# Separate waits for the parts of k, pairs written out, and another setup order in a four-stage attention and FFN kernel

## The diff under test

VectorE's one-row operation waits for the first two of ScalarE's operations on k, the first product for the third, and the second product for the fourth; before, all three waited for the fourth. In the FFN and the last stage the loop over pairs 2 to 5 is replaced by straight code with constants. In the setup of the FFN stage TensorE's first gates wait for one part of the weight corrections in place of all five, the rest is waited for at output tile 2 and at the first correction, and the order of the setup operations on ScalarE and VectorE is another.

```diff
-                    dve.wait_ge(k_sb, f + 1)
+                    dve.wait_ge(k_part, 3 * f + 2)
                     dve.scalar_tensor_tensor(kf[s][0:1, 0, :], vl2[s][0:1, :], L / 2.0, by[0:1, 0, :], ALU.mult, ALU.add).then_inc(dc_ok, 1)
                     if least(f, 1):
                         dve.wait_ge(p_sum, 2 * f)
                     dve.wait_ge(dc_ok, f + 1)
-                    products(bx[:], kf[s], pq, p_mul)
+                    dve.wait_ge(k_part, 3 * f + 3)
+                    dve.tensor_tensor(pq[:, 0:2, :], bx[:], kf[s][:, 0:2, :], ALU.mult).then_inc(p_mul, 1)
+                    dve.wait_ge(k_sb, f + 1)
+                    dve.tensor_tensor(pq[:, 2:4, :], bx[:], kf[s][:, 1:3, :], ALU.mult).then_inc(p_mul, 1)
...
# pairs() of the FFN stage; in the last stage the same
-            pair(0, 0, 0)
-            pair(1, 1, 0)
-            if NPAIR > 4:
-                with eng.Fori(1, NPAIR // 2 - 1) as it:
-                    pair(2 * it, 0, it)
-                    pair(2 * it + 1, 1, it)
-            if NPAIR > 2:
-                pair(NPAIR - 2, 0, NPAIR // 2 - 1)
-                pair(NPAIR - 1, 1, NPAIR // 2 - 1)
+            for i in range(NPAIR):
+                pair(i, i % 2, i // 2)
...
# FFN stage, TensorE: main, correct (tile 0), gates
                 if o >= RING or not first(i):
                     pe.wait_ge(x2_ok, OT * i + o - RING + 1)
+                elif o == 2:
+                    pe.wait_ge(aug_ok, OT // OG)
...
                         pe.wait_ge(s_hi, 2 * (OT // OG))
+                        pe.wait_ge(aug_ok, OT // OG + 1)
                         pe.wait_ge(aug_hi, 2)
...
                     pe.wait_ge(g_lo, 1)
-                    pe.wait_ge(aug_ok, OT // OG + 1)
+                    pe.wait_ge(aug_ok, 1)
...
# FFN stage, ScalarE's setup
-            for om in (1, 2):
-                mask_first(0, om)
-                mask_second(0, om)
+            mask_first(0, 1)
+            mask_second(0, 1)
             gates(0)
+            mask_first(0, 2)
+            mask_second(0, 2)
+            deviation2(0)
             mask_slope(0, GT)
             mask_second(0, GT)
-            deviation2(0)
+            corrections(0)
             mask_first(0, GT + 1)
             mask_second(0, GT + 1)
-            corrections(0)
...
# FFN stage, VectorE's setup
             moments(0, 1)
+            variance2(0)
+            first_guess(0, 1)
+            tokens(0, 0)
+            mask_second(0, GT)
             mask_step(0, 0, 0, GT)
-            first_guess(0, 1)
-            mask_second(0, GT)
-            variance2(0)
-            tokens(0, 0)
             mask_first(0, GT + 1)
             mask_step(0, 0, 0, GT + 1)
```

## The computation

```python
x = x + autocorrelation(layernorm(x), ctx, ctx)   # per column: fft(q) * conj(fft(k)), ifft,
                                                  # top 11 lags, softmax, weighted shifts of v
x = x + lora_ffn(layernorm(x), W, b, A, B, ...)   # x @ W.T + b + the low-rank part of the chosen rank
x = x + channel_attention(layernorm(x), ctx, ...) # mask: the top 60% of the channels of ctx,
                                                  # mean and max of both sets, conv, sigmoid gates
x = x + experts(x, router_weight, ...)            # softmax, top 8 of 64, bias mix
```

## Where the time went without the edit

| | before |
|---|---|
| median of 3 runs | 3401.5 us (3396.3 to 3411.59) |
| profiled execution | 3404.98 us, span 3403.3 us, granted clock 0.955 |
| PE busy | 3051.6 us (90%) |
| DVE busy | 2730.5 us (80%) |
| ACT busy | 2249.8 us (66%) |
| POOL busy | 1586.0 us (47%) |
| instructions | 48962 |
| instruction queues | 1.69 and 1.43 MB |

### Profiler output for the unedited kernel

One profiled execution on the slowest core, in us unless ns is written; L12 is line 12 of the kernel. 1 busy time (PEld: TensorE's weight loads), 2 busy tenths in 40 slices (PEclk: granted clock), 3 DMA queues, 4 the chain that ended last, 5 costly groups with the idle time before them and its releaser, 6 DMA issues. The chain is left out here.

```text
span 3403.3 us, 48962 instructions
## 1 busy us (share of the span) xinstructions
PE 3051.6 (90%) x12866; PEld 1623.7 (48%) x12866; DVE 2730.5 (80%) x7110; ACT 2249.8 (66%) x5928; POOL 1586.0 (47%) x1164
## 2 busy tenths in 40 slices
PE   3999999999999986999999999989999999278887
PEld 1666666666666663444444444434444444223332
DVE  1999999999999994667968788786878878677775
ACT  6787888887878743655756657575666755475561
POOL 3898989899989872012112112211212120045465
PEclk8999999999999997999999999999999999589887
DMA  5555555555565414354736547463644645625452
GB/s 186 154 179 183 153 177 155 176 156 177 175 175 162 134 63 161 112 166 128 198 107 163 162 152 187 124 196 109 170 163 152 180 125 125 196 80 197 185 210 99
DMA packets 273905, 531.79 MB, mean 156 GB/s; under 512 B 34566, under 2 KB 134665, under 8 KB 250905
## 3 DMA queue, kind: packets, MB, share of 16 engines
q1 hardware_dynamic: 244380, 421.67, 40.3%
q10 hardware_dynamic: 18240, 71.34, 8.0%
q0 software_dynamic: 11008, 35.66, 3.1%
HBM read 400.57 MB, written 128.02 MB: 155 GB/s over the span
## 5 line engine op out<-in xcount | busy, mean ns | idle before, releaser
L1019 PE MATMUL acc<-xh,wq 128*128 128x512 f16 x4096 | 1209.0, 382 | 65.2 <-DVE xr L1677 22.0
L1019 PE MATMUL acc<-xl,wq 128*128 128x512 f16 x2048 | 759.9, 381 | 0.5 <-issue 0.5
L1244 ACT ACTIVATE unused<-c_first,minus_guess 128x256 bf16<-128x256 f32 x1024 | 505.2, 494 | 302.8 <-DVE minus_guess L1551 232.3
L1019 PEld LDWEIGHTS acc<-xh,wq 128*128 128x128 f16 x4096 | 400.0, 99 | 557.5 <-issue 47.3
L948 POOL DMA_DIRECT2D c_first<-ctx_pairs x120 | 66.4, 554 | 894.6 <-DVE mk L1602 880.2
L1019 PEld LDWEIGHTS acc<-xl,wq 128*128 128x128 f16 x2048 | 201.1, 98 | 244.1 <-issue 4.7
L423 PEld LDWEIGHTS bu<-m_iz,zf 128*128 128x128 f32 x2048 | 282.4, 193 | 51.7 <-issue 37.7
L423 PE MATMUL bu<-m_iz,zf 128*128 128x128 f32 (+2 forms) x2048 | 296.9, 304 | 6.5 <-POOL zf L272 6.5
L442 PE MATMUL bx<-m_ic,pf 128*128 128x256 f32 x1024 | 240.1, 388 | 10.8 <-POOL pf L336 10.8
L442 PEld LDWEIGHTS bx<-m_ic,pf 128*128 128x128 f32 x1024 | 192.5, 193 | 40.2 <-POOL pf L336 11.6
L1226 ACT ACTIVATE unread<-cf 128x256 bf16<-128x256 f32 x256 | 106.1, 414 | 138.6 <-DVE feat_pair L1650 98.3
(11 more groups left out here) (337 smaller groups left out, 7048.3 us busy)
## 6 DMA issues: line engine op xcount, KB each, us to landing
wq<-w_split SPq DMA_DIRECT2D x512, 256.0 KB, 3.2
x_first<-x SPq DMA_DIRECT2D x16, 2048.0 KB, 7.7
c_first<-ctx SPq DMA_DIRECT2D x64, 512.0 KB, 7.0
xt<-xT SPq DMA_DIRECT2D x64, 512.0 KB
x_pairs<-xo SPq DMA_DIRECT2D x64, 512.0 KB, 3.3
c_first<-ctx_pairs POOLq DMA_DIRECT2D x128, 256.0 KB, 4.5
x<-xn_pairs SPq DMA_DIRECT2D x32, 1024.0 KB, 6.5
out_pairs<-ost SPq DMA_DIRECT2D x32, 1024.0 KB, 4.8
```

Of the source, the lines that this page charges most:

```text
L1019: return pe.matmul(acc[b][:], ws[(WQ * o + k // CK) % WR][:, k % CK, a, :], x[:, k, :], start=start, stop=False)
L1244: act.activation(signs[:, u // 2, t] if n == COUNTS - 1 else unused[u % 2][:], ct[k % CR][:, t], ACT.Sign, bias=guess[q % 2][:, u:u + 1], ...
```

## A guess before measuring

The prediction took the attention chunk's loop to run through TensorE, ScalarE and VectorE, with VectorE waiting for k. Its terms, 17 + 3 + 9 = 29 us, took 3401.5 to 3372 us, range 3340 to 3394 us.

## On the chip

New time over old: 0.9951, so close to no change.

| | before | after |
|---|---|---|
| median | 3401.7 us (14 runs, 3385.12 to 3411.59) | 3383.59 us (14 runs, 3373.24 to 3397.53) |
| ratio after / before | | 0.9951, 95% interval 0.9933 to 0.9968 |
| profiled execution | 3404.98 us, span 3403.3 us | 3373.24 us, span 3371.5 us |
| instructions | 48962 | 46441 |

By the ratio the change makes the kernel 17 us faster (0.0049 of 3401.7; the interval is 11 to 23 us); the medians lie 18 us apart.

The account below looks back on a forecast made before the run.

Parts of the forecast that it names:

- 17 us for the wait for k in the attention stage: Attention stage: removing VectorE's wait for the last part of k gives 0.28 us a chunk, 17 us.
- 3 us for the setup of the FFN stage: Second stage's setup: TensorE's 7.5 us wait for an unneeded correction goes, but VectorE paces the first tiles; 3 us credited.
- 9 us for the written-out pairs: Four middle pairs written out: loop ends, 4.6 us of issue gaps and register work go; 9 us, an estimate, mostly unseen.
- the wait of VectorE for the last part of k would go: Attention stage, ahead of the one-row operation: wait of about 0.8 us a chunk goes, two parts being done earlier.
- the exponentials and the copy of the back half would keep part: Attention stage: exponentials end at 1139.73 regardless, leaving about 0.65 us; the back-half path beside sums of squares does not shorten.
- the 48 us at stake: Attention stage: the most that could come back, 0.8 us in each of some 60 chunks; less was expected.
- 0.28 us a chunk: Attention stage: average gain, with one chunk in four at nothing, one at 0.1 and two at 0.3 to 0.65 us.
- The chunk in four with ScalarE's sums of squares: Attention stage: back-half copy ends at 1125.69, just when VectorE starts on it; this chunk in four gains nothing.

## Review

### Why the prediction came out too fast

The forecast was 3372 us, with a range of 3340 to 3394, and 29 us to be gained: 17 us for the wait for k in the attention stage, 3 us for the setup of the FFN stage, 9 us for the written-out pairs. Measured were 3383.59 us and 17 us (11 to 23). The time lies inside the range, since the range is wide; the sum missed. The three parts done alone gave 5, 3 and 8 us, each give or take some 6 us, and 16 in sum. Within that noise they add up, and the term of the attention stage is the one that failed.

**The main cause of the measured outcome.** The gain stopped at 17 us of the forecast 29 because a second loop, through GpSimd, holds the attention chunk at its length. The wait for k all but vanished (61.7 us in 50 waits of the first 1000 us became 24.0 us in 2, both at the start), and yet four attention chunks take 75.59 us after and 75.69 us before. The loop through GpSimd is as long as the one through the wait, and it was not in the sum. It stands in the trace of the kernel before. GpSimd in one chunk there, with its sums for the inverse transforms (L272 and, of the q products, L336) and the weight split of the FFN stage to come (L325):

```profile
1131.61 2.37 POOL L272 TENSOR_TENSOR zf<-prod_e 128x1024 f32<-128x1024 f32 x1 [1.29 <-DVE prod_e L614]
1133.94 2.36 POOL L272 TENSOR_TENSOR zf<-prod_o 128x1024 f32<-128x1024 f32 x1
1136.26 1.26 POOL L298 TENSOR_TENSOR c_first<-x_first 128x512 f32<-128x512 f32 x1
1137.49 1.27 POOL L299 TENSOR_TENSOR c_first<-x_first 128x512 f32<-128x512 f32 x1
1138.73 1.16 POOL L325 TENSOR_TENSOR w_parts<-w_f,w_parts 128x512 f16<-128x512 f32 x1
1139.84 2.51 POOL L336 TENSOR_TENSOR pf<-prod_q 128x512 f32<-128x512 f32 x2
```

and what TensorE did with the sums of L336, the inverse transform of the q products:

```profile
1142.41 3.72 PE L442 MATMUL bx<-m_ic,pf 128*128 128x256 f32 x16
```

From the moment `prod_e` is there GpSimd works without a pause to 1139.84 + 2.51 = 1142.35 us, and TensorE starts on the sums at 1142.41: no slack, though no wait is shown, since TensorE had come late by its own wait for the weights. The loop closes with the L442 of the chunk before, which starts at 1123.64: the second transform of the weights follows on TensorE at 1127.20 and its first half ends at 1129.08, VectorE starts `prod_e` at 1129.12 and ends at 1131.47, and GpSimd starts again at 1131.61, 7.97 us after L442 did. With 10.80 us of GpSimd (1131.61 to 1142.41) that is 18.77 us, the length of the chunk, and no link of it has more than 0.14 us to spare. Once VectorE was quicker, TensorE came to L442 earlier and waited there, 0.60 us in 42 of the chunks, and VectorE in its turn waited 0.3 us for the second transform in 28 of them, against one before. One of these in the kernel after:

```profile
1029.56 1.23 DVE L613 TENSOR_TENSOR prod_e<-by,kf 128x1024 f32<-128x1024 f32 x1 [0.33 <-PE by L389]
```

With GpSimd's two operations in L336 moved ahead of the one in L325 (1.16 us), on top of the separate waits, four chunks fell to 74.63 us and the time by 15 us, to 3382.89 us with nothing else of the change in it. With that move alone they stayed at 75.70 us. And the trace after has a like test in itself: at the end of the stage, where no weight split is left to do, the chunks follow at 18.29 us (1191.88 to 1210.17) instead of 18.76, while in the kernel before, with the wait for k, they stay at 18.77 there. This test is weaker by itself, since ScalarE's share of the weight split and its sums of squares have ended by then too.

The Trainium skill, in "Perfetto Trace Analysis", section "Identifying the Most-Contended Engine", ranks VectorE, ScalarE and GpSimd by occupancy, and has the first of the ranking optimized first. Between 60 and 1260 us VectorE was busy 1120 us, GpSimd 1062 and ScalarE 938 of 1200 before the change, so that order puts GpSimd behind VectorE; the measurement decides otherwise for this change, since the shorter wait of VectorE alone gave 0.1 us in four chunks and GpSimd held the step. The Trainium skill's "GPSIMD Engine Reference", section "Engine selection", says that an elementwise operation with two inputs is about twice as slow there as on VectorE. The trace agrees: 128x512 f32 took 1.27 us on GpSimd (L299) and 0.68 us on VectorE (L706), one of whose inputs lies in PSUM.

**Point by point.**

- That the wait of VectorE for the last part of k would go, since two parts are done earlier: right, 50 waits in the first 1000 us became 2.
- That the exponentials and the copy of the back half would keep part of the 48 us at stake: right, but hidden behind GpSimd. Forecast was 0.28 us a chunk; with GpSimd's order changed too the chunk gained (75.69 - 74.63) / 4 = 0.27 us. The chunk in four with ScalarE's sums of squares gained only 0.02 us (18.75 us), and VectorE waits 0.37 us for the back half there, as forecast. One chunk in four has a table load of 1.28 us ahead of the exponentials; in these VectorE waited for the exponentials also before (7.3 us in 16 waits), and the step of 19.4 us became 19.57. The other two gained 0.49 and 0.74 us; in them VectorE waits for nothing any more and is busy 17.9 of 18.3 us and 17.7 of 18.0.
- 17 us in the attention stage: wrong, 5 us (-1 to 10) with this part alone. The step that failed is "I take 0.28 us a chunk": the sum followed VectorE, ScalarE and TensorE and left GpSimd out. Most of what came back lies in the last steps of the stage (18.29 in place of 18.77 us, four times) and in the 0.1 us of each four chunks; the last transposes start at 1266.2 to 1266.3 us with the separate waits and at 1271 to 1272 us without them. With GpSimd's order changed as well they start at 1254.4 us, some 17 us earlier: the size forecast, once the second loop was open too.
- 3 us for the setup: borne out in size. With the setup's order alone output tile 4 of the FFN stage starts 4 us earlier, counted from the last transposes, and the time is 3 us less (a loss of 3 to a gain of 9, so the time alone does not tell it from zero). TensorE's 7.5 us of waiting for a weight correction turned into 7.9 us of waiting for VectorE's first x, as VectorE kept all its work.
- 9 us for the written-out pairs: the size was near, 8 us (2 to 14), the reason only in part. The issue gaps on TensorE did not go (4.6 us before, 5.5 us after). What went are VectorE's gaps of 0.4 us ahead of the features, 6.7 us in 16 of them in four pairs, down to one of 0.5 us, and a part of like gaps on GpSimd and ScalarE. That they are what the 8 us consist of was not shown, so the near size is in part luck. Where in the two stages the 8 us lie stays open: four middle pairs with the same loop took 781.4 to 792.6 us in five traces, and the same written-out pairs 788.2 us alone and 772.4 us with the rest of the change. The latter is the trace of the fastest run, and whether the written-out pairs gain more together with the other setup was not shown either.

### What to carry to other kernels

Before a wait is priced, write down every loop that passes through the same stage, with its length, and look for chains that end just in time: an operation that starts 0.06 us after its other input is ready has no slack even where no wait is shown. A wait taken off one of two equal loops turns into a wait on the other; here one edit alone was worth 0.1 us in four chunks, the other nothing, and both together 1.06 us. A stretch where one engine's work runs out, as at the end of a pipeline, is an experiment that the trace already holds, though other engines' work may run out there too.

### What the runs showed of the hardware

The steady pipeline repeats to one or two hundredths of a microsecond: the steps of 18.77 and 19.39 us come back in the kernel before and in the one with GpSimd's two operations moved alone, while whole runs of one kernel scatter over more than 20 us (3373.24 to 3397.53 for the kernel after). Effects of a few microseconds were read from such steps where the stage has them; the FFN stage has none so regular, and there the time alone could speak.
